# Pair attention with gated experts: operand preparation moved between engines, a new order of the opening, and no blank products

## The chip, the cores and the metric

The kernel runs on one core of a Trainium2 chip. The metric is the time of one execution on the device, in microseconds (us). Times inside an execution come from one profiled execution, counted from the start of its span.

## The reference, cut to what matters

64 sequences of 32 tokens with 512 channels, float32. Each sequence's token axis is mixed by one of 16 matrices, then comes causal attention, 32 query heads over 8 key heads of 16 channels, and two linear layers with low-rank experts. All of it is added to x.

```python
h  = einsum('bct,bcd->bdt', x, weights[condition])        # 32x32 mix per sequence
q, k, v = h @ Wq.T, h @ Wk.T, h @ Wv.T                    # rope on q and k
attn = softmax(qr @ kr.T / sqrt(16) + causal)
x1 = x + (attn @ v) @ Wo.T
# gated experts: top 2 of 8 per token, softmax of the two logits
c2 = x1 @ W.T + 2.0 * einsum('bter,bte,eor->bto', x1 @ A, gates, B)
out = x1 + c2 @ Wf.T + bias + sum_e w_e * ((c2 @ Af_e.T) @ Bf_e.T)
```

## The kernel before, in words

Two tiles of 128 tokens (4 sequences each) form a pair; there are 8 pairs (k = 0 to 7) and a tile is cut into two units for scores and softmax, four units a pair. Every engine has its own program, written out by hand: a `body(k)` for pairs 0 to 6 and a tail for the last. In `body(k)` the attention of pair k is done together with the projections of pair n = k + 1 and the output layers of pair p = k - 1. The order of the calls in each engine's program is the order of the work; semaphores tie the engines together.

Products in float32 accuracy are made from three faster products of a high and a low part (`split_product`, L940 to L946: high x high, high x low, low x high). The high part is a rounding copy, on ScalarE; the low part is the rest, a subtraction on VectorE (`low`, L603) or GpSimd (`subtract`, L289). So a tile goes TensorE, ScalarE, VectorE, TensorE: `mix` (L948), `mix_high` (L419), `mix_low` (L606, writes hT_lo), then `project_q` (L958) and `project_kv` (L969). Keys and queries are rotated by `rope_cosines`, `rope_sines` (L614, L626) and a sum on GpSimd (`rope_sum`, L302) or, for pair 0, VectorE (`rope_add`, L634), transposed by `transpose_qk` (L978), and split again by `k_high`, `q_high`, `k_low`, `q_low`. `k_blocks_high` and `k_blocks_low` spread keys over eight blocks. Of a unit: `scores` on TensorE, `add_mask` and `row_max` on VectorE, `shift` on GpSimd, `exps` on ScalarE, `row_sums` with the reciprocal on VectorE (L660 to L664), `normalise` on GpSimd, `probs_T` and `values` on TensorE. Then `output_projection`, `add_residual`, `x1_high`, `x1_low`, `output_layers`.

The gate of a tile: `choose_experts` (L707) makes logits, their largest, its indices, their conversion to float (`idxf`, L715) and two comparisons (L716, L717); `gate_exp` (L467) makes an exponential on ScalarE; `weigh_experts` (L719) makes the weights (`gates`, L727) and the gated hidden tile (L731). `gate_steps` counts these small steps. `transpose_gated` and `add_experts` use the result, `finish` adds the bias.

The second layer is folded into the first before use. `update_product(m)` (L1105, m = 0 to 3) multiplies low-rank factors, scaled by `scale_updates` (L774). `full_weight` adds the matrix that comes by DMA, `full_high` and `full_low` split it, and so do `w2b2_high` and `w2b2_low` with the first layer's matrix. `fused_product(m)` (L1116, m = 0 to 4, 12 products of 512 columns each) multiplies the two; `fused_weight`, `fused_high` and `fused_low` bring the result back into SBUF. The output projection of pair 0 is the first that needs room in the same PSUM banks, its output layers the first to read the fused matrix.

TensorE's program before: 20 blank products on a zeroed tile, then the wait for the constants, then `update_product(0)` and so on, with fused products 0 to 4 all in `body(0)`. The functions that the diff touches follow.

## Time and profile before

| | us |
|---|---|
| median of 3 runs (lowest, highest) | 323.68 (323.51, 323.69) |
| the profiled execution | 323.1 |
| its span | 321.3 |

The span is what the trace covers; the profiled execution's own time is the span and what lies around it. In a row of the trace the columns are: start in us, time in us, engine, line, operation, output and inputs by the program's names, shape, type, and how many instructions of that kind are merged. In square brackets stands the idle time of the engine just before, and what ended it. PE is TensorE, PEld its weight loads, DVE VectorE, ACT ScalarE, POOL GpSimd. Ends of matmuls are modelled. The name L944 stands for every split product.

### The profile page before, as it was taken

How to read it: one execution, taken by the hardware profiler on the slowest of the kernel's cores; microseconds unless marked ns; L12 is line 12 of the kernel's file. 1: busy time of each engine (PE TensorE's matmuls, PEld its weight loads, DVE VectorE, ACT ScalarE, POOL GpSimd, SP SyncE). 2: the span in 40 equal slices, each digit the busy share in tenths (PEclk: the TensorE clock that was granted, in tenths of full speed). 3: DMA queues.
4: the chain of work that ended last, by engine and by line, in shares of the span. 5: the costliest groups of instructions: out<-in, count | busy, mean ns of one | idle time of the engine just before them, and what ended most of it. 6: DMA issues, size and time to landing. Idle time of an engine off the chain costs nothing.

```text
span 321.3 us, 6149 instructions
## 1 busy us (share of the span) xinstructions
PE 304.2 (95%) x2164; PEld 271.1 (84%) x2164; DVE 224.2 (70%) x516; ACT 139.5 (43%) x343; POOL 154.1 (48%) x139
## 2 busy tenths in 40 slices
PE   7897999989999999999999999999999999899995
PEld 7575788768988898979897998889897988797995
DVE  1559877976579666867678757966676858865553
ACT  1547457154724543353626362454435361633210
POOL 1015558967634565345634663456635473553010
PEclk9999799999999999999999999999999999999999
DMA  7942320031004120413023210412040200403001
GB/s 279 411 162 36 146 53 3 11 108 29 25 9 141 44 44 0 114 39 85 1 51 99 50 38 6 143 43 46 0 117 0 51 1 10 114 0 100 35 33 66
DMA packets 33712, 22.03 MB, mean 69 GB/s; under 512 B 21650, under 2 KB 27922, under 8 KB 33298
## 3 DMA queue, kind: packets, MB, share of 16 engines
q1 hardware_dynamic: 32242, 16.12, 18.1%
q10 hardware_dynamic: 1440, 5.52, 4.4%
q8 instruction: 17, 0.28, 0.4%
q14 instruction: 13, 0.11, 0.1%
HBM read 16.39 MB, written 5.24 MB: 67 GB/s over the span
## 4 chain that ended last, share of the span: by engine, by line
PE 52%; DVE 33%; ACT 4%; POOL 4%; issue 3%; DMA 1%; SPq 1%; DVEq 0%
PE b_out L944 17%; PE b_qkv L944 15%; PE b_s L944 5%; DVE rowsum L662 4%; DVE gates L727 3%; DVE rope_cos L623 2%; DVE rope_sin L630 2%; PE b_mix L954 2%; PE b_po L1030 2%; DVE rowmax L658 2%; POOL wqkv_raw L295 2%; PE b_out L1101 2%; DVE idxf L715 2%; PE b_po L1014 2%; ACT Kbd_hi L441 2%
## 5 line engine op out<-in xcount | busy, mean ns | idle before, releaser
L295 POOL TENSOR_TENSOR wqkv_raw<-wqkv_raw,rowmax 128x512 f32<-128x512 f32 x32 | 33.7, 1053 | 54.4 <-DVE rowmax L658 54.4
L944 PE MATMUL b_out<-fw_hi,wfull_hi 128*128 128x324 f32 x208 | 50.0, 313 | 0.7 <-DVE wfull_hi L604 0.7
L300 POOL TENSOR_TENSOR wqkv_raw<-wqkv_raw,rowinv 128x512 f32<-128x512 f32 x32 | 34.7, 1083 | 32.6 <-DVE rowinv L664 32.6
L944 PE MATMUL b_qkv<-wqkv_hi,hT_hi 128*128 128x256 f32 (+1 forms) x120 | 42.2, 352 | 3.7 <-DVE hT_lo L604 3.1
L312 POOL TENSOR_TENSOR Kbd_lo<-kT_lo,const 128x512 fp32r<-128x512 f32 x32 | 33.1, 1055 | 21.7 <-DVE kT_lo L604 21.7
L455 ACT ACTIVATE wqkv_raw<-wqkv_raw 128x512 f32<-128x512 f32 x32 | 20.2, 631 | 51.8 <-POOL wqkv_raw L295 51.8
L944 PE MATMUL b_qkv<-wqkv_lo,hT_hi 128*128 128x256 f32 (+1 forms) x120 | 41.2, 343 | 0.0
L944 PE MATMUL b_qkv<-wqkv_hi,hT_lo 128*128 128x256 f32 (+1 forms) x120 | 41.1, 342 | 0.0
L441 ACT ACTIVATE Kbd_hi<-kT_hi,const 128x128 fp32r<-128x128 f32 x128 | 39.2, 394 | 0.0
L944 PEld LDWEIGHTS b_out<-fw_hi,wfull_hi 128*128 128x128 f32 x208 | 35.7, 188 | 1.7 <-DVE wfull_hi L604 1.0
L944 PE MATMUL b_out<-fw_lo,wfull_hi 128*128 128x324 f32 x104 | 32.2, 310 | 0.0
L662 DVE TENSOR_REDUCE rowsum<-wqkv_raw 128x16 f32<-128x512 f32 x32 | 21.8, 682 | 14.5 <-ACT wqkv_raw L455 14.3
L944 PEld LDWEIGHTS b_qkv<-wqkv_hi,hT_hi 128*128 128x128 f32 x120 | 22.9, 191 | 7.7 <-DVE hT_lo L604 4.9
L304 POOL TENSOR_TENSOR qk<-rope_cos,rope_sin 128x640 f32<-128x640 f32 x14 | 21.9, 1566 | 15.5 <-DVE rope_sin L630 15.5
L944 PE MATMUL b_out<-oT_hi,wo_hi 128*128 128x256 f32 x96 | 26.9, 280 | 0.5 <-DVE oT_lo L604 0.5
L944 PE MATMUL b_out<-oT_hi,wo_lo 128*128 128x256 f32 x96 | 26.8, 279 | 0.0
L944 PE MATMUL b_out<-oT_lo,wo_hi 128*128 128x256 f32 x96 | 26.8, 279 | 0.0
L944 PEld LDWEIGHTS b_qkv<-wqkv_hi,hT_lo 128*128 128x128 f32 x120 | 23.0, 192 | 2.9
L652 DVE TENSOR_TENSOR wqkv_raw<-b_s,const 128x512 f32<-128x512 f32 x32 | 21.8, 680 | 5.1 <-PE b_s L944 5.1
L944 PEld LDWEIGHTS b_qkv<-wqkv_lo,hT_hi 128*128 128x128 f32 x120 | 23.0, 192 | 2.1
L658 DVE TENSOR_REDUCE rowmax<-wqkv_raw 128x16 f32<-128x512 f32 x32 | 21.9, 684 | 0.9
L290 POOL TENSOR_TENSOR wfull_hi<-afbf_sb,wfull_hi 128x512 fp32r<-128x512 f32 x13 | 16.8, 1293 | 11.6 <-ACT wfull_hi L465 11.6
(194 smaller groups left out, 777.0 us busy)
## 6 DMA issues: line engine op xcount, KB each, us to landing
xt<-x_dram SPq DMA_DIRECT2D x16, 256.0 KB, 3.0
wfull<-xT_dram SPq DMA_DIRECT2D x8, 512.0 KB, 3.5
out_dram<-afbf_sb SPq DMA_DIRECT2D x16, 256.0 KB, 2.1
wqkv_raw<-wqkv_dram ACTq DMA_DIRECT2D x4, 384.0 KB, 6.7
w2b_raw<-w2b_dram ACTq DMA_DIRECT2D x1, 1280.0 KB, 8.2
afbf_sb<-afbf_dram ACTq DMA_DIRECT2D x1, 1024.0 KB, 5.0
wbd<-wcond_dram SPq DMA_DIRECT2D x64, 4.0 KB, 1.7
wfull<-wf_dram ACTq DMA_DIRECT2D x1, 1024.0 KB, 5.2
```

What stands on the lines that cost most here:

```text
L290: nc.gpsimd.tensor_tensor(dst, full, high.bitcast(F32), ALU.subtract).then_inc(signal, 1)
L295: nc.gpsimd.tensor_tensor(att[:, u % 2], att[:, u % 2], m, ALU.subtract).then_inc(sm["shifted"], 1)
L300: nc.gpsimd.tensor_tensor(att[:, u % 2], att[:, u % 2], r, ALU.mult).then_inc(sm["normed"], 1)
L304: nc.gpsimd.tensor_tensor(qk[:, :, :], rope_cos[:, :, :], rope_sin[:, :, :], ALU.add).then_inc(sm["roped"], 1)
L312: nc.gpsimd.tensor_tensor(Kbd_lo[:, t, heads, :], kT_lo[:, t, :].unsqueeze(1).broadcast_to(shape), group[:, heads].unsqueeze(2).broadcast_ ...
L441: last = nc.scalar.activation(Kbd_hi[:, t, g, :], kT_hi[:, t, :].bitcast(F32), ACT.Identity, scale=group[:, g:g + 1])
L455: nc.scalar.activation(att[:, u % 2], att[:, u % 2], ACT.Exp, scale=float(HD) ** -0.5).then_inc(sm["expd"], 1)
L652: nc.vector.tensor_tensor(att[:, u % 2], b_s[:, :].rearrange("p (g k) -> p g k", k=S), mask.unsqueeze(1).broadcast_to([P, 2 * HKV, S]), AL ...
L658: nc.vector.tensor_reduce(rowmax[:, u % 2, :], att[:, u % 2], AX.X, ALU.max).then_inc(sm["maxed"], 1)
L662: nc.vector.tensor_reduce(rowsum[:, u % 2, :], att[:, u % 2], AX.X, ALU.add).then_inc(sm["summed"], 1)
L727: step(nc.vector.scalar_tensor_tensor(out=gates[:, :], in0=second[:, :], scalar=gs[:, 1:2], in1=first[:, :], op0=ALU.mult, op1=ALU.add))
L944: last = nc.tensor.matmul(dst, a, b, start=(first and c == 0 and n == 0), stop=(final and c == len(chunks) - 1 and n == 2))
```

## The change

It has five parts.

1. TensorE's 20 blank products are gone, and so is the wait for the constants ahead of its first update product; the constants are waited for at `transpose_qk(0,0)` and loaded behind `load_tokens(0,0)`. The small factors `cw` are loaded first, and the update matrices in two halves, each with its own semaphore. Two update products stand ahead of the first `mix`.
2. The opening has a new order on all engines: `full_weight`, `full_low` and `w2b2_low` come sooner, `w2b2_low` 0 to 2 are on GpSimd (before: 2 and 3), `wo_low` 0 to 3 are on VectorE (before: 2 and 3, the others on GpSimd). `fused_product(0)` stands ahead of `scores(0,0)`, `fused_product(1)` behind `transpose_qk(0,1)`, 2 and 3 in `body(0)`, 4 in `body(1)`. `fused_product(0)` and `project_kv(0,0)` wait chunk by chunk.
3. The conversion to `idxf` moves from VectorE to ScalarE (in `gate_exp`), and the two comparisons into `weigh_experts`. The gated product is a function of its own, `gate_hidden`.
4. The reciprocal is taken out of `row_sums` as `row_inverses`, called behind `weigh_experts` where there is one.
5. `mix(n + 1, 0)` with its high and low part goes ahead of `transpose_qk(n, 1)`, `k_high`, `q_high`, `k_low`, `q_low`; in `body(6)` `output_layers(5,1,0)` goes ahead of `transpose_qk(7,1)`. In the tail `x1_low_last(p)` goes ahead of `row_sums(q,3)`, and `x1_high(p,1)` ahead of `exps(q,3)`.

The diff, cut:

```diff
@@ -21,7 +21,7 @@
...
-CHOOSE_STEPS, GATE_STEPS = 6, 9
+CHOOSE_STEPS, GATE_STEPS = 3, 8
@@ -37,7 +37,6 @@
...
-BLANK_PRODUCTS = 20
@@ -192,7 +192,6 @@
...
-            sp.dma_start(const[:, :], consts).then_inc(sm["const_in"], 16)
@@ -257,6 +256,7 @@
...
             load_tokens(0, 0)
+            sp.dma_start(const[:, :], consts).then_inc(sm["const_in"], 16)
@@ -355,25 +355,26 @@
...
                 k_blocks_low(n, 0)
-                normalise(k, 3)
-                if k == 0:
-                    fused_low(2)
-                    wo_low(1)
+                if k > 0:
+                    normalise(k, 3)
...
                     rope_sum(n, 1)
+                    if k == 0:
+                        normalise(k, 3)
...
                 if k == 0:
+                    fused_low(2)
...
+            w2b2_low(0)
+            w2b2_low(1)
             k_blocks_low(0, 0)
-            for c in range(C // 2, C):
-                pool.wait_ge(sm["w2b2_h"], c + 1)
-                subtract(w2b2_lo[:, c, :], w2b2_raw[:, c, :], w2b2_hi[:, c, :], sm["w2b2_l"])
+            w2b2_low(2)
@@ -393,8 +394,9 @@
...
         def _(act):
-            for dst, src in ((afbf_sb[:, :, :], afbf), (cw[:, 0:2, :], cs)):
-                act.dma_start(dst, src).then_inc(sm["update_in"], 16)
+            act.dma_start(cw[:, 0:2, :], cs).then_inc(sm["cw_in"], 16)
+            for e in range(2):
+                act.dma_start(afbf_sb[:, e::2, :], afbf[:, e::2, :]).then_inc(update_in[e], 16)
@@ -468,6 +470,8 @@
...
+                act.wait_ge(sm["gate_steps"], GATE_STEPS * (2 * p + t) + CHOOSE_STEPS)
+                nc.scalar.copy(idxf[:, :], idx8[:, 0:2]).then_inc(sm["gate_exp"], 1)
@@ -535,10 +538,10 @@
...
                     gate_exp(p, 1)
+                if pair(n + 1):
+                    mix_high(n + 1, 0)
...
                 q_high(n, 1)
-                if pair(n + 1):
-                    mix_high(n + 1, 0)
@@ -551,22 +554,23 @@
...
             value_copy(0, 0)
+            full_high(0)
+            full_high(1)
+            w2b2_high(0)
+            full_high(2)
             mix_high(0, 1)
-            w2b2_high(0)
             w2b2_high(1)
+            w2b2_high(2)
+            w2b2_high(3)
...
             q_high(0, 0)
+            full_high(3)
...
             value_copy(0, 1)
-            w2b2_high(2)
-            w2b2_high(3)
             mix_high(1, 0)
-            full_high(0)
-            full_high(1)
-            full_high(2)
...
             q_high(0, 1)
-            full_high(3)
+            fused_high(0)
@@ -660,6 +664,8 @@
...
+            def row_inverses(k, u):
@@ -711,21 +717,22 @@
...
-                step(nc.vector.max_index(idx8[:, :], top8[:, :], logits[:, :]))
-                step(nc.vector.tensor_copy(idxf[:, :], idx8[:, 0:2]))
+                count(nc.vector.max_index(idx8[:, :], top8[:, :], logits[:, :]))
+            def weigh_experts(p, t):
+                count, step = gate_counters(GATE_STEPS * (2 * p + t) + CHOOSE_STEPS)
+                dve.wait_ge(sm["gate_exp"], 2 * (2 * p + t) + 2)
...
-            def weigh_experts(p, t):
-                low_bank = output_banks(p, t)[0]
-                count, step = gate_counters(GATE_STEPS * (2 * p + t) + CHOOSE_STEPS)
-                dve.wait_ge(sm["gate_exp"], 2 * p + t + 1)
...
-                step(nc.vector.scalar_tensor_tensor(out=gates[:, :], in0=second[:, :], scalar=gs[:, 1:2],
-                                                    in1=first[:, :], op0=ALU.mult, op1=ALU.add))
+                count(nc.vector.scalar_tensor_tensor(out=gates[:, :], in0=second[:, :], scalar=gs[:, 1:2],
+                                                     in1=first[:, :], op0=ALU.mult, op1=ALU.add))
+            def gate_hidden(p, t):
+                low_bank = output_banks(p, t)[0]
+                dve.wait_ge(sm["gate_steps"], GATE_STEPS * (2 * p + t + 1))
@@ -792,11 +808,17 @@
...
                 row_max(k, 1)
+                if k == 0:
+                    fused_weight(1)
                 if k == 1:
-                    fused_weight(C)
+                    for c in range(1, C):
+                        wo_low(c)
...
                 row_sums(k, 1)
+                row_inverses(k, 1)
+                if k == 1:
+                    fused_weight(C)
@@ -805,39 +827,34 @@
...
                 row_max(k, 2)
-                if k == 0:
-                    fused_weight(0)
...
                 row_sums(k, 2)
+                row_inverses(k, 2)
...
                 if k == 0:
-                    fused_weight(1)
+                    fused_weight(2)
...
                     choose_experts(p, 0)
-                if k == 0:
-                    fused_weight(2)
                 row_sums(k, 3)
-                if k == 0:
-                    for c in range(C // 2, C):
-                        dve.wait_ge(sm["wo_h"], C)
-                        low(wo_lo[:, c, :], wo_raw[:, c, :], wo_hi[:, c, :], sm["wo_l"])
-                    dve.wait_ge(sm["a2r_h"], 1)
-                    low(fw_lo[:, :, 0:ROUT], a2r_sb[:, :, :], fw_hi[:, :, 0:ROUT], sm["a2r_l"])
...
                     weigh_experts(p, 0)
+                row_inverses(k, 3)
+                if pair(p):
+                    gate_hidden(p, 0)
...
                     rope_cosines(n, 1)
+                if pair(p):
+                    gh_low(p, 0)
+                if k in (0, PAIRS - 2):
                     rope_sines(n, 1)
-                if pair(p):
-                    gh_low(p, 0)
@@ -849,16 +866,21 @@
...
                 if k == 0:
+                    wo_low(0)
+                    router_low()
...
                     weigh_experts(p, 1)
+                row_inverses(n, 0)
+                if pair(p):
+                    gate_hidden(p, 1)
+                if pair(n + 1):
+                    mix_low(n + 1, 0)
...
                 q_low(n, 1)
-                if pair(n + 1):
-                    mix_low(n + 1, 0)
@@ -869,17 +891,21 @@
...
             mix_low(0, 0)
+            full_weight(0)
+            full_weight(1)
+            full_weight(2)
+            full_low(0)
...
             rope_add(0, 0)
-            full_weight(0)
+            full_low(1)
+            full_weight(3)
...
             q_low(0, 0)
-            full_weight(1)
-            full_weight(2)
-            w2b2_low(0)
-            w2b2_low(1)
+            full_low(2)
+            w2b2_low(3)
+            full_low(3)
@@ -888,12 +914,9 @@
...
             q_low(0, 1)
-            full_weight(3)
+            fused_weight(0)
             row_sums(0, 0)
-            full_low(0)
-            full_low(1)
-            full_low(2)
-            full_low(3)
+            row_inverses(0, 0)
@@ -903,24 +926,29 @@
...
             row_sums(q, 1)
+            row_inverses(q, 1)
...
             row_sums(q, 2)
+            row_inverses(q, 2)
...
             add_residual(p, 1)
+            x1_low_last(p)
             row_sums(q, 3)
-            x1_low_last(p)
+            row_inverses(q, 3)
...
             weigh_experts(p, 0)
+            gate_hidden(p, 0)
...
             weigh_experts(p, 1)
+            gate_hidden(p, 1)
@@ -971,12 +1001,18 @@
...
                     pe.wait_ge(sm["hT_l"], t + 1)
-                    pe.wait_ge(sm["wqkv_l"], C)
-                split_product(projected(n, t)[:, D:QKV], [(hT_hi[:, t, c], hT_lo[:, t, c], wqkv_hi[:, c, D:QKV],
-                                                 wqkv_lo[:, c, D:QKV]) for c in range(C)]).then_inc(sm["kv_done"], 1)
+                for c in range(C):
+                    if (n, t) == (0, 0):
+                        pe.wait_ge(sm["wqkv_l"], c + 1)
+                    last = split_product(projected(n, t)[:, D:QKV],
+                                         [(hT_hi[:, t, c], hT_lo[:, t, c], wqkv_hi[:, c, D:QKV], wqkv_lo[:, c, D:QKV])],
+                                         c == 0, c == C - 1)
+                last.then_inc(sm["kv_done"], 1)
...
                 pe.wait_ge(sm["roped"], 2 * n + t + 1)
+                if (n, t) == (0, 0):
+                    pe.wait_ge(sm["const_in"], 16)
@@ -1103,31 +1138,39 @@
...
             def update_product(m):
-                if m == 0:
-                    pe.wait_ge(sm["update_in"], 16 * 2)
-                    pe.wait_ge(sm["scaled"], 3)
...
                 for e in range(2):
+                    if m == 0:
+                        pe.wait_ge(update_in[e], 16)
+                        pe.wait_ge(sm["scaled"], 2 + e)
...
                 if m == 0:
-                    pe.wait_ge(sm["wfull_l"], C)
-                    pe.wait_ge(sm["w2b2_l"], C)
+                    pe.wait_ge(sm["wfull_sb"], C)
...
                 cols = slice(P * m, P * m + P)
-                last = split_product(b_out[m % 2][:, :], [(w2b2_hi[:, c, cols], w2b2_lo[:, c, cols], wfull_hi[:, c, :],
-                                                           wfull_lo[:, c, :]) for c in range(C)])
+                for c in range(C):
+                    if m == 0:
+                        pe.wait_ge(sm["wfull_l"], c + 1)
+                        if c < C - 1:
+                            pe.wait_ge(sm["w2b2_l_pool"], c + 1)
+                        else:
+                            pe.wait_ge(sm["w2b2_l"], 1)
+                    last = split_product(b_out[m % 2][:, :], [(w2b2_hi[:, c, cols], w2b2_lo[:, c, cols], wfull_hi[:, c, :],
+                                                               wfull_lo[:, c, :])], c == 0, c == C - 1)
...
                 scores(k, 1)
+                if k == 1:
+                    fused_product(4)
@@ -1138,11 +1181,9 @@
...
-                if k == 0:
-                    fused_product(0)
...
                 if k == 0:
-                    fused_product(1)
+                    fused_product(2)
@@ -1152,7 +1193,7 @@
...
                 if k == 0:
-                    fused_product(2)
+                    fused_product(3)
@@ -1171,46 +1210,39 @@
...
                     add_experts(p, 0)
-                if k == 0:
-                    fused_product(4)
-                    transpose_qk(n, 1)
-                elif k < PAIRS - 2:
+                if 0 < k < PAIRS - 2:
...
                     output_layers(p, 1, 1)
-                    transpose_qk(n, 1)
-                else:
-                    transpose_qk(n, 1)
-                    output_layers(p, 1, 0)
...
                     mix(n + 1, 0)
+                if k == PAIRS - 2:
+                    output_layers(p, 1, 0)
+                transpose_qk(n, 1)
...
-            pe.wait_ge(sm["zeroed"], 2)
-            blank = Vbd[:, 1, 0].rearrange("p h d -> p (h d)")
-            for _ in range(BLANK_PRODUCTS):
-                nc.tensor.matmul(b_o[:, 0:P], blank, blank, start=True, stop=True)
-            pe.wait_ge(sm["const_in"], 16)
             update_product(0)
+            update_product(1)
             mix(0, 0)
-            update_product(1)
+            update_product(2)
...
             mix(0, 1)
-            update_product(2)
+            update_product(3)
...
             mix(1, 0)
-            update_product(3)
+            fused_product(0)
...
             transpose_qk(0, 1)
+            fused_product(1)
```

## Rows read from the trace of the kernel before

**Rows 1.** The page, part 1: busy us, share of span, instructions.
```profile
...
PE 304.2 (95%) x2164; PEld 271.1 (84%) x2164; DVE 224.2 (70%) x516; ACT 139.5 (43%) x343; POOL 154.1 (48%) x139
```

**Rows 2.** Waits of PE: for whom; us in total, times, longest.
```profile
...
PE b_qkv L944 <- DVE hT_lo L604: 3.1, 6, 1.4
...
PE b_out L1091 <- DVE wqkv_raw L731: 0.8, 5, 0.2
PE b_qkv L983 <- POOL qk L304: 0.8, 2, 0.4
PE b_po L1014 <- POOL wqkv_raw L300: 0.8, 1, 0.8
PE b_out L944 <- DVE wfull_hi L604: 0.7, 1, 0.7
```

**Rows 3.** PE in order of time, 2 to 14 us: start, us, line, count.
```profile
...
2.59 1.70 PE L1196 MATMUL b_po<-Vbd 128*128 128x128 f32 x7
...
5.36 1.89 PE L1196 MATMUL b_po<-Vbd 128*128 128x128 f32 x14
...
8.32 1.88 PE L1112 MATMUL b_out<-afbf_sb 128*128 128x512 f32 x4
...
13.58 0.44 PE L944 MATMUL b_qkv<-wqkv_hi,hT_hi 128*128 128x256 f32 x1
```

**Rows 4.** The same for DVE and ACT, 6 to 14 us.
```profile
...
6.67 0.16 DVE L776 TENSOR_TENSOR cw<-cw 128x2 f32<-128x2 f32 x1 [6.67 <-DMA cw<-cs_dram]
...
11.02 0.83 ACT L412 CAST wqkv_hi<-wqkv_raw 128x768 fp32r<-128x768 f32 x1 [0.40 <-DMA wqkv_raw<-wqkv_dram]
```

**Rows 5.** Windows: length, busy us of each engine, granted clock (PEclk), DMA.
```profile
...
28.87:33.21 4.34, 1.77 (x12) 1.34 (x12) 4.30 (x7) 1.14 (x3) 1.66 (x2) 0.98 0.45 142
33.00:36.40 3.40, 3.19 (x8) 2.57 (x9) 2.15 (x6) 2.70 (x8) 2.86 (x4) 0.50 0.66 245
```

**Rows 6.** PE in order of time: the first product of pair 2.
```profile
...
69.00 0.50 PE L944 MATMUL b_qkv<-wqkv_hi,hT_hi 128*128 128x512 f32 x1 [1.42 <-DVE hT_lo L604]
```

**Rows 7.** POOL and DVE in order of time, 26 to 62 us.
```profile
...
26.56 3.10 POOL L290 TENSOR_TENSOR w2b_lo<-w2b_raw,w2b_hi 128x640 fp32r<-128x640 f32 x2 [1.51 <-ACT w2b_hi L417]
...
28.31 2.04 DVE L638 TENSOR_TENSOR qk<-rope_cos,rope_sin 128x640 f32<-128x640 f32 x1
...
58.43 1.57 DVE L604 TENSOR_TENSOR fw_lo<-a2r_sb,fw_hi 128x544 fp32r<-128x544 f32 x1
59.92 0.81 DVE L623 TENSOR_TENSOR rope_cos<-b_qkv,const 128x640 f32<-128x640 f32 x1
```

**Rows 8.** PE in order of time, 104 to 140 us: one period.
```profile
...
104.06 0.51 PE L944 MATMUL b_qkv<-wqkv_hi,hT_hi 128*128 128x512 f32 x1 [0.33 <-DVE hT_lo L604]
...
137.82 0.37 PE L944 MATMUL b_s<-Kbd_hi,QT_hi 128*128 128x256 f32 x1
...
139.13 0.50 PE L944 MATMUL b_qkv<-wqkv_hi,hT_hi 128*128 128x512 f32 x1 [0.34 <-DVE hT_lo L604]
```

**Rows 9.** The chain that ended last, 240 to 260 us: start, us, what.
```profile
...
244.32 3.07 PE b_qkv L944 x12
...
251.68 0.72 PE b_s L944 x6
```

**Rows 10.** Lines L715 and L727: durations in ns, least, median, most.
```profile
...
L715 DVE CAST idxf<-idx x16: 168/487/700, 89.1 to 313.2; 128x2 f32<-128x2 uint32 x16
...
L727 DVE SCALAR_TENSOR_TENSOR gates<-second,gs,first x16: 206/1010/1015, 91.2 to 314.0; 128x8 f32<-128x8 f32 x16
```

**Rows 11.** POOL and DVE in order of time, 101 to 102 us.
```profile
...
101.16 1.05 POOL L300 TENSOR_TENSOR wqkv_raw<-wqkv_raw,rowinv 128x512 f32<-128x512 f32 x1 [1.38 <-DVE rowinv L664]
101.22 1.01 DVE L727 SCALAR_TENSOR_TENSOR gates<-second,gs,first 128x8 f32<-128x8 f32 x1
```

**Rows 12.** PE and DVE in order of time, 271 to 275 us.
```profile
...
271.98 0.33 PE L983 MATMUL b_qkv<-const,qk 128*128 128x128 f32 x1 [0.40 <-POOL qk L304]
...
274.56 0.17 DVE L712 TENSOR_TENSOR logits<-b_out,wqkv_raw 128x8 f32<-128x8 f32 x1 [0.99 <-PE b_out L944]
```

46 lines of the change are left out of this document (26 added, 20 removed).

## The prediction

> **What bounds the kernel now.** I read the page first. TensorE is busy 95% of a span of 321.3 us [rows 1]. So TensorE is the bound, and almost nothing can be won but its idle time, its time at the lower clock, and what stands ahead of its first real product. The list of who waited for whom says what TensorE stood still for: VectorE's `hT_lo` in 6 waits, `gh` in 5, the rotated `qk` from GpSimd in 2, one normalised tile, one low part of x1 [rows 2]. In order of time these fall into three stretches, which I cost apart: the opening up to the first product of pair 2 at 69.00 us [rows 6]; five equal periods of 35.07 us, from one start of `project_q` to the next (104.06 to 139.13) [rows 8]; the last pair and the tail.
>
> **The change, part by part. The head.** The blanks fill TensorE from about 2 to 8 us. In 1.70 us 7 of their records run, later 14 in 1.89 us: TensorE starts at half rate (1.2 GHz) and is at 2.4 GHz by 5.4 us [rows 3]. The page prints the full clock there, but the spacing of the records contradicts it, and I go by the spacing. The first update product starts at 8.32 us and takes 1.88 us at the full clock [rows 3]. Without blanks it starts cold, as soon as half the update matrices are in. Today VectorE scales at 6.67 us, because `cw` is queued behind the whole 1 MB [rows 4]. With `cw` first and 0.5 MB behind it I estimate 5.2 us. Ahead of `project_kv(0,0)` TensorE then has three update products (1.88 us each less some 0.16 of overlap) and one `mix` (about 0.9), 6.1 us of full-clock work. If it is cold for the 3.4 us that the blanks needed from their start (2.0 to about 5.4) that costs half, 1.7 us, so it ends at 5.2 + 6.1 + 1.7 = 13.0 us. `project_kv` starts at 13.58 us now [rows 3], and cannot start sooner, because the last `wqkv` chunk lands at 11.02, and ACT's cast (0.83) [rows 4], VectorE's low part of the chunk and its `hT_lo` follow one another from there. The new order leaves these three in front of the product, so the per-chunk waits buy nothing. **Head: 0.** Bounds: -0.4 (now the second update product overlaps that start) to +1.7 (cold twice as long). `const` now goes behind eight queue entries of SP (four value loads and four `wbd` issues) and its first reader is at 18 us; moved onto ACT's queue is nothing. `wbd` lands a little earlier at best.
>
> **The opening, 13.6 to 69.0 us.** Between 28.87 and 33.21 us TensorE is busy 1.77 us of 4.34, so 2.6 idle; then it runs from 33.00 to 36.40 at a granted clock of 0.50 (1.2 GHz), busy for 3.2 us, half of which, 1.5, is lost [rows 5]. Later it waits 1.42 us for `hT_lo` of pair 2 [rows 6] and 0.9 in two short waits. In all some 6.5 us could be won. The new order places two of the five fused products (each 12 products of 512 columns like a `project_q`, which took 3.07 us with its restart [rows 9], so some 2.8) in front of `scores(0,0)` and behind `transpose_qk(0,1)`, where TensorE waited; the low parts they need are made from 14 us on, in a hole of VectorE. I take this part as won: 2.6 idle and 1.5 by the clock, 4.1. Against it: SBUF-to-SBUF work of VectorE beside GpSimd's. `rope_add` took 2.04 us where 0.8 is usual, since two `w2b_lo` of GpSimd (3.10 us, 1.55 each) ran until 29.66 [rows 7]. Three `w2b2_low` on GpSimd now lie beside `rope_add` and `full_low`; I charge 1.0 for that.
> The other end is `project_q(2,0)`. It needs `hT_lo` and `QT_lo` of VectorE, which come after rope, mask, bias and softmax work. VectorE got to `rope_cosines(1,1)` only at 59.92, after `wo_lo` and 1.57 us of `router_low` [rows 7]; TensorE's part of this body loses three fused products and gets one back ahead of `project_q(2,0)`, 5.6 us less. Walking both queues by these durations TensorE is ready for pair 2 at some 61 to 62 us and VectorE at 64 to 65: rope at 53, then the 9 us that lie today between 59.92 and 69.00, then `wo_low(0)` and `router_low` (1.3 us free, 3 beside GpSimd's `fused_low`). So VectorE decides: I take 65.0, **a gain of 4.0**. Bounds: 8.5 if the walk of TensorE decides, 1 if the charges for GpSimd double and the clock falls again.
> Body 1 gets three `wo_low` ahead of `row_sums(1,1)`, where VectorE now waits for the exponential of ScalarE, longer than their 2 us: 0. If that cover were gone, 2 us would stand ahead of the first `output_projection`.
>
> **Five periods.** VectorE's conversion to `idxf` has a median of 487 ns and a least of 168, the `gates` product 1010 and 206 [rows 10]. The reason is in the next pair of rows: GpSimd's normalise runs 101.16 to 102.21, `gates` 101.22 to 102.23 [rows 11]. The change takes the conversion to ScalarE (about 0.25 us, behind `gate_exp`, and `row_sums` of 0.7 us covers it on VectorE) and moves the reciprocal that starts normalise behind `gates`. That frees (487-168) + (1010-206) ns and the 168: 1.3 us of VectorE right before `hT_lo`. TensorE's gain is less: from the start of `scores` at 137.82 to that of `project_q` at 139.13 are 1.31 us [rows 8], where the six products of a `scores` take 0.72 [rows 9]: 0.6, of which the profile calls 0.34 idle. Ahead of `transpose_gated` it waits 0.16 (0.8 in 5) [rows 2]. Ahead of `transpose_qk` it waits for GpSimd's sum, 0.4 in the last pair [rows 12], some 0.3 in a period; `mix` now stands between. Sum 0.6 + 0.2 + 0.3, so **1.1 us a period, 5.5 in five**. Bounds: 0.4 (if q_low, now last, arrives as late) and 1.4. Normalise of a unit comes some 0.3 us later against its own past; `probs_T(k,3)` comes 8 us behind: free.
> The Trainium skill ("SBUF — State Buffer", Who interferes with whom) says that VectorE and GpSimd share one port pair, taken whole by whoever starts first, and that a VectorE operation with two SBUF inputs is among those that need it. The trace agrees: 1010 against 206 ns. It speaks against the opening of this change, where more such pairs meet; by the rule alone the charge would be a whole GpSimd operation, 1.55, for each meeting.
>
> **Last pair.** TensorE waits 0.40 for `qk` [rows 12], 0.8 for a normalised tile, 0.7 for x1's low part [rows 2]. `output_layers(5,1,0)` now goes ahead of `transpose_qk(7,1)`, so `logits`, for which VectorE stands 0.99 until 274.56 [rows 12], comes 1.2 us sooner; `kT_lo`, `Kbd_lo` and the softmax chain behind it some 1.0. The last x1 subtraction goes ahead of `row_sums(q,3)` and its wait for the exponential: the 0.7 goes with its restart, 1.0. **2.0 us**; bounds 0.8 and 2.8. The last eight gate chains lose a VectorE hop and gain one over ScalarE: 0.
>
> **Sum.** 0 + 4.0 + 5.5 + 2.0 = 11.5 us. The profiled execution took 323.1 us (span 321.3 and 1.8 around it), so 311.6; the median of the runs is 0.6 above the profiled one, so **312.2 us**.
>
> **Rivals.** (A) The wait only changes its name: in the periods TensorE also waits for `QT_lo`, which the change puts last in VectorE's queue. If VectorE's chain is as long as it was (weigh's small steps each exposed to GpSimd's sum), the periods gain 0.4 instead of 1.1: 312.2 + 3.5 = 315.7. For it: `hT_lo` and `QT_lo` simply trade places. Against: 1.3 us of work is off that queue. (B) The clock falls once more in the opening: TensorE may stand 3 us ahead of `project_q(2,0)`, and the trace shows that after the thin stretch of 28.87 to 33.21 us the clock fell to half for 3.4 us, 1.5 us lost [rows 5]: 313.7, and 315 if it falls twice. The Trainium skill ("TensorE: Matmul & The Clock Gate", The HAM clock gate) says that the throttled state is the default and that activity lifts it; the trace agrees with its first blanks (7 records in 1.70 us, then 14 in 1.89) [rows 3]. (C) TensorE decides the opening, VectorE keeps up: 4.0 becomes up to 8, 308.2. For: body 0 holds about 24 us of work for each of them. (D) Slower than before. Without blanks TensorE stays at 1.2 GHz deep into the opening, as each new wait interrupts the climb. Each us there costs half; to eat 11.5 us it takes 23 us more at the lower level, to about 32 us: beyond that the kernel is slower, at 325 if it lasts to 35 us. Against it: the work of the first 20 us is dense. (E) The reordering does nothing in the opening, as VectorE is full from 25 us on: 316.2.
>
> **Chances.** The sum as it stands 0.44; A 0.16; B 0.15; C 0.14; D 0.04; E 0.07. The range leaves out D and the far ends of E and C: 307.5 to 317. About 0.2% (0.65 us) is what a measurement of this kernel can tell from none. Faster 0.95, the same 0.01, slower 0.04.
>
> **What would show it.** Right: no half clock at 33 us; the first product of pair 2 near 65 us, preceded by a wait for VectorE; periods of 34.0 us; `gates` at 0.2 us; the first update product's records at half rate, and `project_kv(0,0)` still at 13.6. Wrong: pair 2 by 62 us (C), periods of 34.7 with a wait for `QT_lo` (A), a stretch at 0.50 in 60 to 70 us (B), low clock past 12 us (D).

## The result and the profile after

The changed kernel takes 315.74 us (median of 4 runs, 315.36 to 316.30) against 323.60 us before on the same chip: a ratio of 0.976, 95% interval 0.974 to 0.978. The forecast was 312.2 us, in a range of 307.5 to 317.0: right in its sign, 3.5 us too low. The profiled execution took 316.3 us with a span of 314.5 us; before, the span was 321.3. It is the slowest of the four executions of the changed kernel (the others have spans of 313.6, 313.6 and 314.3).

I divide the spans at three starts: `project_kv(0,0)` and the first products of pairs 2 and 7. The rows are in the order-of-time view of PE (start, us, engine, line, operation, tiles, idle time before it and who ended that). Of the kernel after:

```profile
6.66 2.04 PE L1147 MATMUL b_out<-afbf_sb 128*128 128x512 f32 x2 [6.66 <-DVE afbf_sb L787]
9.49 5.03 PE L1147 MATMUL b_out<-afbf_sb 128*128 128x512 f32 x6 [0.79 <-DVE afbf_sb L787]
14.36 1.05 PE L984 MATMUL b_mix<-wbd,xt 128*128 128x128 f32 x8
15.26 1.88 PE L1147 MATMUL b_s<-afbf_sb 128*128 128x512 f32 x4
16.82 0.43 PE L974 MATMUL b_qkv<-wqkv_hi,hT_hi 128*128 128x256 f32 x1
...
70.35 0.47 PE L974 MATMUL b_qkv<-wqkv_hi,hT_hi 128*128 128x512 f32 x1 [2.55 <-DVE QT_lo L608]
...
78.93 0.36 PE L974 MATMUL b_out<-oT_hi,wo_hi 128*128 128x256 f32 x1 [1.32 <-DVE oT_lo L608]
...
239.79 0.40 PE L974 MATMUL b_qkv<-wqkv_hi,hT_hi 128*128 128x512 f32 x1
```

`project_kv(0,0)` starts at 16.82 us where it was at 13.58 [rows 3], and pair 2 at 70.35 where it was at 69.00 [rows 6]: by that point the changed kernel is behind. The first product of pair 7 is at 239.79 (before 244.32, [rows 9]).

| stretch | before, us | after, us | gained | forecast |
|---|---|---|---|---|
| start to `project_kv(0,0)` | 13.58 | 16.82 | -3.24 | 0 |
| from there to the first product of pair 2 | 55.42 | 53.53 | 1.89 | 4.0 |
| from there to the first product of pair 7 | 175.32 | 169.44 | 5.88 | 5.5 |
| from there to the end | 76.98 | 74.71 | 2.27 | 2.0 |
| span | 321.3 | 314.5 | 6.8 | 11.5 |

One update product (four records at some 0.43 us) has moved from behind the first mark to ahead of it, so the first two lines belong together: -1.35 us up to pair 2. The loss of 3.24 is that of the slowest execution. In the experiments below the part behind `project_kv(0,0)` is the same within 0.2 us; if it is so here, the other three executions started `project_kv(0,0)` at 15.9 to 16.6 us and lost 2.3 to 3.0 (an estimate from their spans less 297.7).

In the steady part the profile shows no idle time of TensorE. The windows view (length, then busy us of PE, PEld, DVE, ACT, POOL, granted clock, DMA share, GB/s) says so of the kernel after:

```profile
60.00:71.00 11.00, 7.30 (x47) 5.62 (x46) 10.79 (x18) 5.09 (x14) 8.09 (x6) 1.00 0.31 86
71.00:80.00 9.00, 7.68 (x58) 6.73 (x57) 8.06 (x12) 2.88 (x6) 6.99 (x6) 1.00 0.05 11
80.00:240.00 160.00, 160.00 (x1218) 147.78 (x1218) 106.29 (x281) 74.83 (x198) 85.94 (x76) 1.00 0.21 56
```

In the last row PE is busy for 160.00 of 160.00 us; since the ends of products are modelled, gaps of a few tenths can hide in that (e8 below has one). In the first it works 7.30 of 11 us while VectorE is busy for 10.79: VectorE decides there.

What VectorE does in a period, ahead of `scores`, reads as forecast. DVE and POOL of the kernel after, in order of time:

```profile
136.03 0.20 DVE L730 SCALAR_TENSOR_TENSOR gates<-second,gs,first 128x8 f32<-128x8 f32 x1
136.15 0.24 DVE L670 RECIPROCAL rowinv<-rowsum 128x16 f32<-128x16 f32 x1
136.31 0.30 DVE L738 SCALAR_TENSOR_TENSOR wqkv_raw<-b_out,gs,gates 128x128 f32<-128x128 f32 x1
...
136.47 1.05 POOL L301 TENSOR_TENSOR wqkv_raw<-wqkv_raw,rowinv 128x512 f32<-128x512 f32 x1 [0.98 <-DVE rowinv L670]
```

`gates` takes 0.20 us where it took 1.01 beside normalise [rows 11], because normalise now starts 0.24 us after `gates` has ended. The period is 33.72 us (starts of `project_q` at 104.95, 138.67, 172.39, 206.09, 239.79), 1.35 less than 35.07 [rows 8]. The first interval, 70.35 to 104.95, is 34.60 and holds the wait of 1.32 us at 78.93.

### The profile page after: what moved, and what is told of

Same layout as the page of the kernel before. It is cut to its first block, busy times and chain, and to the rows that moved or that the text cites. A ratio compares the mean times of both kernels' runs of the same rounds, so it can differ in the third digit from the quotient of the medians.

```text
span 314.5 us, 6075 instructions
## 1 busy us (share of the span) xinstructions
PE 296.0 (94%) x2124; PEld 264.2 (84%) x2124; DVE 210.1 (67%) x501; ACT 141.4 (45%) x359; POOL 155.1 (49%) x138
## 3 DMA queue, kind: packets, MB, share of 16 engines
q10 hardware_dynamic: 1840, 5.52, 4.9%
## 4 chain that ended last, share of the span: by engine, by line
PE 71%; DVE 2%; POOL 1%; issue 0%; ACT 0%; DVEq 0%
PE b_out L974 26%; PE b_qkv L974 19%; PE b_s L974 7%; PE b_po L1066 4%; PE b_po L1050 4%; PE b_mix L984 3%; PE b_out L1136 2%; PE b_qkv L1021 2%; PE b_out L1134 1%; PE b_out L1126 1%; PE b_po L974 1%; PE b_qkv L1019 0%; PE b_mix L1066 0%; POOL wqkv_raw L301 0%; POOL wqkv_raw L296 0%
## 5 line engine op out<-in xcount | busy, mean ns | idle before, releaser
L301 POOL TENSOR_TENSOR wqkv_raw<-wqkv_raw,rowinv 128x512 f32<-128x512 f32 x32 | 33.6, 1051 | 26.5 <-DVE rowinv L670 26.4
L974 PE MATMUL b_qkv<-wqkv_hi,hT_hi 128*128 128x256 f32 (+1 forms) x120 | 40.8, 340 | 2.6 <-DVE QT_lo L608 2.6
L313 POOL TENSOR_TENSOR Kbd_lo<-kT_lo,const 128x512 fp32r<-128x512 f32 x32 | 34.0, 1083 | 1.4 <-DVE kT_lo L608 1.4
```

The lines of the kernel that those rows point to most:

```text
L301: nc.gpsimd.tensor_tensor(att[:, u % 2], att[:, u % 2], r, ALU.mult).then_inc(sm["normed"], 1)
L313: nc.gpsimd.tensor_tensor(Kbd_lo[:, t, heads, :], kT_lo[:, t, :].unsqueeze(1).broadcast_to(shape), group[:, heads].unsqueeze(2).broadcast_ ...
L974: last = nc.tensor.matmul(dst, a, b, start=(first and c == 0 and n == 0), stop=(final and c == len(chunks) - 1 and n == 2))
```

## The experiments

Every kernel here was run beside the kernel before on the same chip in five rounds; e9 has four runs. There were three chips, one for e1 to e4, one for e5 to e8, one for e9 to e12; the kernel before had a median of 323.1 us on each. The line of the changed kernel is the comparison above, where before had 323.60, so medians are up to 0.5 us apart from that alone, and the ratio is the safer comparison with it. One number sorts them: the span less the start of `project_kv(0,0)`. It is given as "rest".

| kernel | median, us | ratio [95%] | first update | `project_kv(0,0)` | rest |
|---|---|---|---|---|---|
| before | 323.1 | 1 | 8.32 | 13.58 | 307.7 |
| after | 315.74 | 0.976 [0.974, 0.978] | 6.66 | 16.82 | 297.7 |
| e1, blanks back | 315.87 | 0.978 [0.976, 0.979] | 8.94 | 15.88 | 297.5 |
| e2, old loads | 314.75 | 0.975 [0.973, 0.976] | 7.68 | 15.06 | 297.5 |
| e3, both | 314.33 | 0.973 [0.971, 0.974] | 8.51 | 14.40 | 297.6 |
| e10, one load behind `cw` | 315.01 | 0.974 [0.973, 0.976] | 7.45 | 16.00 | 297.6 |
| e7, e3 and filler products | 314.25 | 0.973 [0.972, 0.974] | 8.68 | 14.57 | 297.5 |
| e4, steady parts alone | 315.43 | 0.975 [0.974, 0.976] | 8.15 | 13.97 | 299.7 |
| e8, reciprocal first | 317.93 | 0.985 [0.983, 0.986] | 6.20 | 16.45 | 299.5 |
| e9, old place of `mix` | 318.67 | 0.987 [0.986, 0.989] | 6.78 | 16.45 | 299.6 |
| e5, three steps moved | 314.73 | 0.973 [0.972, 0.975] | 6.45 | 14.69 | 296.5 |
| e11, e2 and e5 | 312.91 | 0.968 [0.967, 0.970] | 7.47 | 16.49 | 295.6 |
| e6, e3 and e5 | 311.75 | 0.966 [0.964, 0.967] | 8.41 | 14.30 | 295.6 |
| e12, e6 and one order more | 310.76 | 0.962 [0.961, 0.964] | 7.94 | 13.83 | 294.8 |

The last three columns are of one profiled execution each, the median is of all. The head differs between executions of the same code up to there: from 14.69 to 16.82 us in e5, e9, e8 and the kernel after, from 15.06 to 16.49 in e2 and e11. The rest of kernels with the same code behind the head differs by 0.2 us at most (after, e1, e2, e3, e10). So small differences are read from "rest", and medians say what they are worth.

### The head: e1, e2, e3, e10

My theory at this point: the head lost 3.2 us through three things, the cold TensorE, the update matrices that land later, and the `wqkv` chunks that land later. e1 puts the blanks back:

```
+            pe.wait_ge(sm["zeroed"], 2)
+            for _ in range(20):
+                nc.tensor.matmul(b_o[:, 0:P], blank, blank, start=True, stop=True)
             update_product(0)
             update_product(1)
```

> The changed kernel (315.74 us) with the 20 blank products put back ahead of update_product(0), nothing else. Theory T: of the 3.2 us by which project_kv(0,0) starts later (16.82 against 13.58), about 1.0 is the cold clock of the update products (the six records from 9.49 take 5.03 us) and 2.3 is the late landing of the wqkv chunks (13.37 against 11.02). With blanks the six records take 2.6 us, and then wqkv decides: project_kv at 15.8, total 314.7. Rival U: the cold clock is all of it: project_kv near 13.6 and total 312.5. Rival V: VectorE sets the whole opening: total stays within 0.3 of 315.7, though project_kv starts sooner.

e2 undoes the new order of the loads, one transfer of 1 MB and then `cw`:

```
-            act.dma_start(cw[:, 0:2, :], cs).then_inc(sm["cw_in"], 16)
-            for e in range(2):
-                act.dma_start(afbf_sb[:, e::2, :], afbf[:, e::2, :]).then_inc(update_in[e], 16)
+            act.dma_start(afbf_sb[:, :, :], afbf).then_inc(update_in[0], 16)
+            act.dma_start(cw[:, 0:2, :], cs).then_inc(sm["cw_in"], 16)
```

> The changed kernel with the loads of the update matrices as before: one transfer of 1 MB, then cw; everything else as changed, no blanks. T: the last wqkv chunk lands at 11.0 again, the first update product starts near 7.3 us, later than now, is cold for 3 to 6 us, project_kv starts at 15.0 to 15.5, total 314.2. U: no gain or worse, since the cold products start later: 315.7 to 316.5. V: within 0.3 of 315.7.

e3 is both edits.

> Both: the blanks and the loads as before, under the new order of everything else. T: project_kv at 13.6 to 13.9 as before the change, 3.0 us sooner than changed, and all of it reaches the end: 312.7. U: as with blanks alone. V: within 0.3 of 315.7, the first product of pair 2 still near 70 us.

e1: `project_kv(0,0)` at 15.88, as theory T has it, but the median did not move (315.87, which is rival V's). The head of the profiled execution is 0.94 us shorter and its rest is the same (297.5), so not VectorE but longer heads in the other executions would explain it; they have no trace, and this is not shown. e2: 15.06 and 314.75, near the expected 314.2. e3: 14.40 where 13.6 to 13.9 would have been the head of before; 314.33, not 312.7. Part of that is the third update product: from the first one to `project_kv(0,0)` it is 5.26 us before (13.58 less 8.32) and 5.89 in e3. The heads of e1 and e2, PE in order of time, first e1:

```profile
8.94 3.60 PE L1147 MATMUL b_out<-afbf_sb 128*128 128x512 f32 x8
12.38 1.05 PE L984 MATMUL b_mix<-wbd,xt 128*128 128x128 f32 x8
13.27 1.88 PE L1147 MATMUL b_s<-afbf_sb 128*128 128x512 f32 x4
15.88 0.39 PE L974 MATMUL b_qkv<-wqkv_hi,hT_hi 128*128 128x256 f32 x1 [0.73 <-DVE hT_lo L608]
```

and e2:

```profile
7.68 5.09 PE L1146 MATMUL b_out<-afbf_sb 128*128 128x512 f32 x8 [7.68 <-DVE afbf_sb L786]
12.61 1.05 PE L983 MATMUL b_mix<-wbd,xt 128*128 128x128 f32 x8
...
15.06 0.44 PE L973 MATMUL b_qkv<-wqkv_hi,hT_hi 128*128 128x256 f32 x1
```

The eight products of 512 columns take 3.60 us in e1, behind the blanks, and 5.09 in e2 without them; in the kernel after six of them take 5.03. At the upper level of the clock (2.4 GHz) eight take 3.4 (12.38 less 8.94), at the lower one (1.2 GHz) twice that, 6.8. With TensorE at the upper level all the way, `project_kv(0,0)` follows the first update product by 5.89 us in e3, e6, e7 and e12 alike (14.40 less 8.51, 14.30 less 8.41, 14.57 less 8.68, 13.83 less 7.94). What stands above 5.89 is lost: 1.49 in e2, 2.66 in e10, 3.13 in e11, all with one load, and 2.35 in e5, 3.78 in e9, 4.36 in e8 and 4.27 in the kernel after, with the split one. Of the 4.27, 1.12 is the wait for the second half of the matrices (two products at 0.85 us each, twice 0.43, end at 8.37, and the next starts at 9.49; by the modelled ends the profile calls 0.79 of it idle). The same wait is 1.2 in e9, 2.0 in e8 and absent in e5, where the second half landed sooner. So without blanks the lower clock costs 1.5 to 3.2 us, and the amount differs between executions of the same code: e2 and e11 have 1.49 and 3.13. The Trainium skill ("TensorE: Matmul & The Clock Gate", The HAM clock gate) says that the throttled state is the default and that activity lifts it; the trace agrees, eight first products in 5.09 to 6.72 us against 3.4.

In e1 the blanks push the first update product to 8.94, and then `project_kv` waits 0.73 for `hT_lo`: that is the third thing, the late `wqkv` chunk. Which part of the new loads delays it is what e10 asks: one transfer of 1 MB, but with `cw` still ahead.

> The changed kernel with the 1 MB of the update matrices in one transfer, but with cw still queued ahead of it, and no blanks. It tells what delayed the wqkv chunks. Theory S (the split into two strided halves, packets of 2048 bytes instead of 8192, lowers the rate): the last wqkv cast starts at 11.0 to 11.5 us as in e2_whole, first update product at 7.5 to 7.8, project_kv(0,0) at 15.0, median 314.7. Rival W (the small cw in front is what delays all the rest): last wqkv cast at 12.5 or later, project_kv(0,0) at 16 or later, median 315.7.

The cast of the last chunk (ACT in order of time) starts at 13.37 in the kernel after, 13.40 in e1, 11.22 in e10, 11.09 in e2, 11.02 before [rows 4]. So in these profiles the split delays it by 2.15 us and `cw` in front does nothing: theory S, for the loads. Over all profiles the cast starts at 12.11 to 13.92 with the split load (e5 and e8 are the ends) and at 10.48 to 11.22 with the whole one, so the delay is there each time, but its size is not fixed. Theory S's forecast of 15.0 for `project_kv(0,0)` failed (16.00), because TensorE was at the lower clock for longer than in e2 (the eight products took 6.26 us). The page's part on DMA queues shows the split: before (first line) and after.

```profile
q10 hardware_dynamic: 1440, 5.52, 4.4%
```

```profile
q10 hardware_dynamic: 1840, 5.52, 4.9%
```

The same 5.52 MB go in 400 packets more. The windows of before and of after show the rate (last column, GB/s):

```profile
4.00:6.00 2.00, 2.00 (x13) 2.00 (x12) 0.00 (x0) 1.28 (x1) 0.00 (x0) 1.00 0.94 360
6.00:8.00 2.00, 2.00 (x21) 2.00 (x20) 1.04 (x3) 0.01 (x1) 0.00 (x0) 1.00 1.07 416
```

```profile
4.00:6.00 2.00, 0.00 (x0) 0.00 (x0) 0.00 (x0) 1.25 (x1) 0.00 (x0) 1.00 0.89 252
6.00:8.00 2.00, 1.34 (x2) 0.50 (x2) 0.49 (x1) 0.04 (x1) 0.00 (x0) 1.00 1.01 325
```

The DMA engines are as busy as before (0.89 against 0.94) and move 252 GB/s instead of 360. From 6 to 8 us all five profiles with the split load have 314 to 347 GB/s, all nine with the whole one 384 to 416; from 4 to 6 us they have 222 to 360 (the 360 is e8) and 347 to 413. Two halves that are each contiguous in memory were not tried, so what part the stride has and what part the smaller packets is open. And VectorE can scale the first half only at 6.03 us, where `cw`, queued behind the whole 1 MB, was there at 6.67 [rows 4].

### What the opening and the head are worth together: e4

e4 is the kernel before with the steady parts of the change alone: the gate chain (`idxf` on ScalarE, reciprocals behind `gates`), `mix` ahead of `transpose_qk` with the parts that belong to it, and the order of the last pair. Opening, loads and blanks are those of before.

> The kernel before with parts 3, 4 and 5 of the change alone (idxf on ScalarE, comparisons behind it, reciprocal behind gates, mix ahead of transpose_qk, the order of the last pair); opening, loads and blanks as before, save that in body 0 too mix goes ahead of transpose_qk and the reciprocal stays next to row_sums. T: the periods (35.07 to 33.72) and the tail (2.3) gain 5.9 + 2.3 less what the first period had from the opening: 315.5, the same as the whole change, so the opening's reordering, its loads and the missing blanks together are worth nothing. Rival W: the periods gain only because the opening brings VectorE ahead: 319 or more.

Measured 315.43, 0.975 [0.974, 0.976], against 0.976 [0.974, 0.978] of the whole change: theory T. The opening, the loads and the blanks taken out are together worth nothing that these runs can tell. In parts they are not nothing: the rest is 299.7 in e4 and 297.7 after, so the reordered opening gains 2.0 us behind the head, and the new head loses 2.85 (16.82 less 13.97) in the profiled executions. e3 has the loads and the blanks of e4 and the new opening, on the same chip: it is 1.1 us faster by the medians and 1.7 by the profiled spans (312.0 against 313.7). That is what the reordered opening is worth alone.

### What a period is made of: e8, e9

e8 puts each reciprocal right behind its row sum again, ahead of `gates`:

```
                 row_sums(k, 3)
+                row_inverses(k, 3)
                 if pair(p):
                     weigh_experts(p, 0)
-                row_inverses(k, 3)
```

The second place, `row_inverses(n, 0)` and `weigh_experts(p, 1)`, is edited in the same way, so both gates of a period are concerned.

> The changed kernel with each reciprocal directly behind its row_sums again, ahead of weigh_experts; all else as changed. Theory P (GpSimd's normalise blocks gates): gates is back at 1.0 us, VectorE's QT_lo, which now ends 0.3 us ahead of its use, comes 0.5 us late, the period goes from 33.72 to about 34.2, the total to 318.2. Rival Q (TensorE is the bound in the periods and VectorE has room): gates may take 1.0 us, but the period stays within 0.1 of 33.72 and the total within 0.6 of 315.7.

Measured 317.93; periods of 34.06 us (104.85, 138.91, 172.95, 206.98, 241.02). DVE and POOL of e8 in the same place:

```profile
135.58 0.25 DVE L670 RECIPROCAL rowinv<-rowsum 128x16 f32<-128x16 f32 x1
...
136.19 0.79 DVE L730 SCALAR_TENSOR_TENSOR gates<-second,gs,first 128x8 f32<-128x8 f32 x1
...
135.91 1.05 POOL L301 TENSOR_TENSOR wqkv_raw<-wqkv_raw,rowinv 128x512 f32<-128x512 f32 x1 [0.45 <-DVE rowinv L670]
```

`gates` starts 0.28 us after normalise and ends 0.02 after it: it is 0.79 long instead of 0.20. Nothing else was edited, so this is the contention itself. The Trainium skill ("SBUF — State Buffer", Who interferes with whom) says that such a VectorE operation and GpSimd share a port pair that is held exclusively; the trace agrees, 0.79 against 0.20 us. It costs 0.34 us a period, less than the 0.59 that each of the two `gates` of a period loses; the remainder must lie in time that VectorE had to spare, which is argued and not shown. PE in order of time shows where it arrives, ahead of `project_q`, and that the profile calls none of it idle (e8 first, then the kernel after):

```profile
138.51 0.28 PE L974 MATMUL b_s<-Kbd_hi,QT_lo 128*128 128x256 f32 x1
138.91 0.47 PE L974 MATMUL b_qkv<-wqkv_hi,hT_hi 128*128 128x512 f32 x1
```

```profile
138.55 0.28 PE L974 MATMUL b_s<-Kbd_hi,QT_lo 128*128 128x256 f32 x1
138.67 0.40 PE L974 MATMUL b_qkv<-wqkv_hi,hT_hi 128*128 128x512 f32 x1
```

0.40 us against 0.12 from the last product of `scores` to the first of `project_q`: 0.28 of the 0.34.

e9 undoes the other part: in bodies 1 to 5 `transpose_qk(n,1)` is ahead of `mix(n+1,0)` again, and `k_high`, `q_high`, `k_low`, `q_low` ahead of the two parts of `mix`.

> The changed kernel with one part of its steady order undone: in bodies 1 to 5 transpose_qk(n,1) stands ahead of mix(n+1,0) again, and k_high, q_high, k_low, q_low ahead of the high and low parts of mix. Theory P (mix served as cover for GpSimd's sum of the rotated qk; without it TensorE waits some 0.3 to 0.4 us ahead of transpose_qk in each period, which the profile of the kernel before showed): periods 34.0 to 34.1 us instead of 33.72, median 317.2 to 317.6. Rival Q (VectorE's shorter gate chain alone sets the period, and the order of mix and transpose_qk is worth nothing): periods 33.7, median 315.7. With e8 (reciprocals ahead of the gates: 34.06) it tells how the 1.35 us of a period divide.

Periods of 34.10 us (104.92, 139.02, 173.12, 207.22, 241.33), 0.38 more, as theory P has it. The median, 318.67, is 1.1 above its expectation, but the profiled execution took 317.8 and was the fastest of the four: by its periods 315.7 + 1.9 = 317.6. Where the other executions took 0.6 to 1.8 us more is not shown; they have no trace. PE of e9, in order of time:

```profile
135.52 0.33 PE L1023 MATMUL b_qkv<-const,qk 128*128 128x128 f32 x1 [0.17 <-POOL qk L305]
136.12 1.06 PE L988 MATMUL b_mix<-wbd,xt 128*128 128x128 f32 x8
```

From the first of the 24 products ahead to the transpose are 3.87 us, where `mix` follows them after 3.55 in the kernel after: 0.32 us, of which the profile calls 0.17 a wait for `qk`. So of 1.35 us a period the place of `mix` gives 0.38 and the place of the reciprocals 0.34; the 0.63 left are the conversion on ScalarE and what the parts give only together. These were not separated.

By place, however, all of it can be read. The starts of TensorE's products in the period up to 139.13 before and up to 138.67 after, each taken from the start of its `project_q`, give: 0.37 for `mix` and `transpose_qk` (from the last output product to `probs_T` 1.95 us before, 1.58 after, 1.96 in e9), 0.60 around `project_q` (0.50 ahead of it and 0.10 in its first product), and 0.38 ahead of the two `transpose_gated` (0.16 and 0.22), which wait for what the gate chain makes.

### The opening: e5, e7, e11, e6, e12

VectorE in order of time, the kernel after, in the 3.5 us for which GpSimd makes two low parts (last row, POOL):

```profile
58.50 0.82 DVE L627 TENSOR_TENSOR rope_cos<-b_qkv,const 128x640 f32<-128x640 f32 x1 [1.14 <-ACT vst L429]
...
63.00 1.35 DVE L608 TENSOR_TENSOR wo_lo<-w2b_raw,wo_hi 128x512 fp32r<-128x512 f32 x1
64.27 1.81 DVE L608 TENSOR_TENSOR fw_lo<-a2r_sb,fw_hi 128x544 fp32r<-128x544 f32 x1
66.00 1.26 DVE L703 CAST idsf<-ids 128x16 f32<-128x16 int32 x1
...
69.52 0.68 DVE L608 TENSOR_TENSOR QT_lo<-b_qkv,QT_hi 128x512 fp32r<-128x512 f32 x1
...
63.76 3.48 POOL L291 TENSOR_TENSOR fw_lo<-wfull,fw_hi 128x512 fp32r<-128x512 f32 x2
```

The first row is `rope_cosines(1,1)`. `wo_low(0)`, `router_low` and `language_biases` stand ahead of `row_sums(1,0)` and take 4.9 us (63.00 to 67.89) while TensorE waits for `QT_lo`. e5 moves them to where VectorE waits:

```
                 row_max(k, 2)
+                if k == 0:
+                    language_biases()
+                if k == 1:
+                    router_low()
...
                 row_inverses(k, 3)
+                if k == 0:
+                    wo_low(0)
...
-                    wo_low(0)
-                    router_low()
-                    language_biases()
```

> The changed kernel with three steps of VectorE taken out of the stretch between o_low(0,0) and row_sums(1,0): language_biases goes into the wait ahead of row_sums(0,2), wo_low(0) behind the reciprocal of unit (0,3), router_low into body 1. Theory L: these three (63.00 to 67.8 us, stretched by GpSimd's two fused_low) are what makes TensorE wait 2.55 us for QT_lo at 70.35 us; without them the first product of pair 2 starts at 67.7, with no wait above 0.5, and the total is 312.9. Rival M: the chain of the softmax (exponential of unit (1,0) at 63.83, its sum, the reciprocal) decides: the wait stays above 1.5 us and the total above 314.5.

The wait of 2.55 us is gone, and pair 2 starts at 67.55 with no wait at all, as theory L has it. But the median is 314.73, 1.0 better (0.9 by the ratios, whose intervals overlap), not 2.8: the time is rival M's. The rest is 1.2 us shorter. PE's waits in e5, in order of time:

```profile
58.70 0.39 PE L978 MATMUL b_s<-Kbd_hi,QT_hi 128*128 128x256 f32 x1 [0.86 <-POOL Kbd_lo L313]
60.96 0.33 PE L1023 MATMUL b_qkv<-const,qk 128*128 128x128 f32 x1 [0.37 <-POOL qk L305]
...
63.40 0.66 PE L1070 MATMUL b_po<-wqkv_raw,Vbd 128*64 128x128 f32 x8 [0.78 <-DVE oT_lo L608]
...
75.70 0.35 PE L978 MATMUL b_out<-oT_hi,wo_hi 128*128 128x256 f32 x1 [0.95 <-DVE oT_lo L608]
```

and the one for `qk` in the kernel after:

```profile
61.79 0.33 PE L1019 MATMUL b_qkv<-const,qk 128*128 128x128 f32 x1 [0.85 <-POOL qk L305]
```

New are the first, 0.86 for `Kbd_lo`, and the third, 0.78 for `oT_lo`; the waits for `qk` and ahead of the output projection were there and became shorter (0.85 to 0.37, 1.32 to 0.95). And this execution lost 0.8 us early, when the first `full_weight` waited 1.69 us for its matrix from the DMA queue. In e6 and e11, with the old loads, it did not wait, and the rest is 295.6, 2.0 less than with the three steps in place (297.6 in e3). The old loads do not rule it out: in e12, whose head is the shortest, the same wait is 1.44 us.

e7 asks what the clock does there. In six of the eight profiles with the long wait ahead of pair 2 the clock falls behind it. Windows of e2:

```profile
60.00:68.50 8.50, 5.71 (x35) 4.27 (x35) 8.36 (x14) 5.09 (x14) 6.50 (x5) 1.00 0.37 107
68.60:72.00 3.40, 3.40 (x8) 2.75 (x9) 3.37 (x5) 0.63 (x1) 2.18 (x2) 0.50 0.02 5
72.00:76.00 4.00, 4.00 (x33) 3.48 (x33) 3.06 (x5) 1.27 (x3) 3.79 (x4) 1.00 0.00 0
```

TensorE works 5.71 of 8.50 us and then has a granted clock of 0.50 (1.2 GHz) for 3.4 us. In the kernel after and in e1 the same wait is followed by no fall. e7 is e3 with ten products that nobody reads in the place of the wait:

```
                     fused_product(4)
+                    for _ in range(10):
+                        nc.tensor.matmul(b_out1[:, 0:P], ident, ident, start=True, stop=True)
```

> The kernel of the run before with loads and blanks (314.33 us, its five runs 1.6 us apart), with ten more blank products behind fused_product(4), in the place where TensorE waits 2.55 us for QT_lo. They take some 2 us of that wait and delay nothing. Theory K: some executions lose up to 1.7 us to a stretch at 0.50 that follows this wait (67.55 to 70.97 us in its profile), others do not; with the wait filled none does: median 313.3, runs within 0.5 us of each other, no stretch at 0.50 near 70 us. Rival N: the spread comes from the loads at the head: median and spread stay, 314.3 and over 1 us.

The fall is gone, and the median is 314.25 against 314.33: no gain, where theory K had one. The time that the lower clock takes is time that TensorE would have waited a little later, in the kernel after 1.32 us for `oT_lo` at 78.93; e2, with the fall, has no such wait, and its rest is the same 297.5; in e7, without the fall, the wait is back (1.30 us). The scatter of the runs became smaller (0.8 us between the ends instead of 1.6), which with five runs each may be chance.

e11 and e6 put e5's edit on the old loads, without and with blanks.

> e6_best without its 20 blank products: the 1 MB in one transfer ahead of cw, and language_biases, wo_low(0), router_low moved away from project_q(2,0). It prices the blanks where VectorE's wait ahead of pair 2 no longer hides them. Theory H (the head's 0.7 us, project_kv(0,0) at 15.0 instead of 14.3, reaches the end once that wait is gone): median 312.4 to 312.6. Rival (the blanks are worth nothing there either): 311.8.

> All that the runs so far point to: the changed kernel with the loads as before, the blanks, and the three relocated steps. If the pieces add (2.4 us of the head, 2.6 of the wait, and up to 1 us of clock), 310.7. If the head's gain is hidden again behind VectorE, 312.5.

e6: 311.75 us; e11: 312.91. e6 lies between its two forecasts (310.7 and 312.5). Here the blanks are worth 1.2 us by the medians, more than the 0.7 of theory H; e3 and e2 differ by 0.4, in scatter of 1.3 to 1.6. The two kernels ran on different chips, and the intervals of their ratios just touch. The rests are equal, 295.6; in the profiled executions the head differs by 2.19 (16.49 against 14.30), but that of e11 is its slowest. Of e6's waits the longest behind pair 2 is 0.95 us for `oT_lo` ahead of the first output projection (ahead of pair 2 it has 0.88 for `Kbd_lo` and 0.78 for `oT_lo`). The kernel after has it too, 1.32, and shows how it comes about. VectorE, then ScalarE:

```profile
71.44 3.59 DVE L608 TENSOR_TENSOR wo_lo<-w2b_raw,wo_hi 128x512 fp32r<-128x512 f32 x3
...
75.83 0.63 DVE L775 COPY wfull<-b_out 128x512 f32<-128x512 f32 x1
77.36 0.82 DVE L627 TENSOR_TENSOR rope_cos<-b_qkv,const 128x640 f32<-128x640 f32 x1 [0.91 <-issue]
78.11 0.68 DVE L608 TENSOR_TENSOR oT_lo<-b_po,oT_hi 128x512 fp32r<-128x512 f32 x1
```

```profile
76.49 0.62 ACT L487 CAST bc_hi<-wfull 128x512 fp32r<-128x512 f32 x1 [2.79 <-DVE wfull L775]
77.02 0.26 ACT L429 COPY vst<-b_qkv 128x128 f32<-128x128 f32 x1
```

`fused_weight(C)` (75.83) now stands behind `row_sums(1,1)`, ScalarE waits 2.79 us for it with `fused_high(C)`, `value_copy` stands behind that, and `rope_cosines` behind the copy. So `oT_lo` is late although VectorE stands still for 0.91 us just ahead. e12 lets ScalarE make `oT_hi` and VectorE `oT_lo` first, in body 1 alone (the old places keep them for the other bodies):

```
 act:            if k == 1:
+                    o_high(p, 1)
                     fused_high(C)
 dve:
+                if k == 1:
+                    o_low(p, 1)
                 rope_cosines(n, 0)
```

> e6_best, and in body 1 alone o_high(0,1) ahead of fused_high and value_copy on ScalarE, o_low(0,1) ahead of rope_cosines on VectorE, which stands idle 0.91 us there. In e6_best TensorE waits 0.95 us for this oT_lo ahead of the first output_projection (74.47). Theory V (the wait is real and nothing stands behind it): it goes, output_projection starts at 73.4 to 73.7, median 310.8 to 311.0. Rival (it turns into a wait for qk or kT_lo in the same body): no such wait, but the next project_q at its old distance, median 311.7.

310.76 us, ratio 0.9622 [0.961, 0.964], as theory V has it: the wait is gone, the projection starts at 73.17, and the first products of pairs 2 and 7 are 167.76 us apart instead of 168.89. Pair 2 itself comes 0.3 us later behind the head than in e6, so the rest is 0.8 less and not 1.1. This is the fastest kernel here, 5.0 us below the changed one (4.5 by the ratios). The three `wo_low` are where they were (3.59 us), so the wait was not their doing alone. Of the page, busy us and share of the span for e12:

```profile
PE 298.4 (97%) x2164; PEld 269.1 (87%) x2164; DVE 209.8 (68%) x501; ACT 141.7 (46%) x359; POOL 154.9 (50%) x138
```

## Why the prediction was right or wrong

**The bound and the three stretches: right.** TensorE was the bound, and what was won is its idle time.

**The forecast as a whole.** 315.74 lies in the range, and the sign and most of the gain were right, but partly by luck. By stages the forecast missed the profiled execution by 4.7 us (3.24 + 2.11 too much for the first two, 0.38 + 0.27 too little for the last two; 316.3 against 311.6). The medians show only 3.5, because the sum took the median as 0.6 above the profiled execution, and here it is 0.56 below it.

**The head: wrong, 3.24 us lost where 0 was forecast,** outside its own bound of 1.7. The sum was 5.2 + 6.1 + 1.7 = 13.0. The terms measured 6.66 for the first update product, 5.89 for the work (taken from the heads with blanks), 1.12 for a wait that the sum did not have, and 3.15 for the lower clock. First, the 5.2 took half of the data to come in less time, and the split moved the data at 252 GB/s where the whole moved at 360; over four executions of this head the first product starts at 6.20 to 6.78. Second, the first half feeds only half of the first product, so TensorE starts, and then waits for the other. Third, the time at the lower clock was taken from the blanks (they started at 2 us and TensorE was at full rate by 5.4), and here it was nearly all of the eight products (3.15 us lost of at most 3.4; 1.5 to 3.1 in the other profiles without blanks). The upper bound, +1.7, was "cold twice as long"; it lacked the late data. The step "the order leaves the three in front, so the per-chunk waits buy nothing" held, and hid that the chunk itself would come 2.35 us later; e1 shows that this becomes the bound as soon as TensorE is at the upper clock.

**The opening: right in its mechanism, 1.9 where 4.0 was forecast.** VectorE decides at `project_q(2,0)`, as said. Measured from the later head, the first product of pair 2 is at 70.35 - 3.24 = 67.1, not 65.0. The walk from `rope_cosines(1,1)` on was right: forecast 12 us (53 to 65), measured 11.85 (58.50 to 70.35), with the three steps at 4.9 us where the two low parts were charged 3 and `language_biases` was in the 9 us that were kept. Its start was wrong: 58.50 - 3.24 = 55.3, not 53. The row shows that VectorE came to it out of a wait of 1.14 us for a ScalarE copy of TensorE's result, and ahead of that out of two waits of 1.8 us for exponentials. The forecast had let VectorE's queue run through to 53 without the products it waits for.

**Five periods: right.** The stretch gave 5.88 us where 5.5 was forecast. Four of its intervals give 1.35 each where 1.1 was forecast, and the first, with its wait for `oT_lo`, gives 0.5. The split was 0.6 ahead of `project_q`, 0.2 ahead of `transpose_gated` and 0.3 for `mix`; measured by place it is 0.60, 0.38 and 0.37, so what was undercounted is that `transpose_gated` waits twice a period. e9 gives 0.38 for `mix`, and e8 shows 0.34 for the place of the reciprocals alone. Rival A, the wait that changes its name to `QT_lo`, did not come: `QT_lo` ends at 138.42 (137.74 + 0.68, DVE of the kernel after), and TensorE goes on at 138.67 without a wait.

**Three `wo_low` in body 1: not free, and not in the sum.** They take 3.59 us instead of 2, beside GpSimd's shift and `Kbd_lo`. The exponential that was to cover them is done at 73.69 (73.06 + 0.63, ACT), and `row_sums(1,1)` starts at 74.95, so some 1.3 us stand uncovered. That is not the whole of the 1.32 us ahead of the first output projection: `fused_weight(C)` and `fused_high(C)`, moved behind `row_sums(1,1)` and the exponential in the same part of the change, hold up `value_copy` and `rope_cosines`, and e12 removes the wait with the `wo_low` in place. The forecast had named the place and a price of 2 us without cover, and had not named this path. No run has the `wo_low` alone elsewhere, so the shares are open.

**The last pair: right,** 2.27 for 2.0. PE's remaining waits there are 0.61 for the sum of the residual and 0.31 for normalise.

**Rival B, the clock falls again ahead of pair 2:** it does, in six of eight profiles with the long wait, though not in that of the changed kernel, and costs nothing that e7 or the rests can show. The fall at 33 us, which the forecast counted as won, is gone (granted clock 1.00 from 28 to 40 us). Rival E had the right time, 316.2, for the wrong reason: the opening did gain behind its head, and the head ate it.

## What to carry to other kernels

Ask of each transfer that is cut into pieces what its packets become, and of each product that may start sooner whether all it reads comes sooner: here 1 MB in two strided halves came later as a whole, and filler products that keep TensorE at its upper clock were worth some 1.2 us once less behind them hid it, and 0.4 or nothing before. On an engine that paces a stretch, move what is not due (three steps, 4.9 us, in front of the one result that TensorE waited for) into that engine's own waits; each such move uncovered the next wait, so read the profile again behind each. Small two-input operations of VectorE should not start beside a long GpSimd operation: ordering two reciprocals behind `gates` gave 0.34 us a period.

## What the runs showed of the hardware

- The length of TensorE's start at the lower clock differs between executions: with the same code up to there, eight first products took 5.09 us in one profile and 6.72 in another. This moves the whole kernel, since the rest of five kernels with the same code behind the head is the same within 0.2 us.
- While a load of 1 MB in two strided halves (400 more packets) was under way, the DMA engines moved 314 to 347 GB/s from 6 to 8 us in five profiles, and 384 to 416 in nine with the whole load, about as busy (0.86 to 1.04 against 1.01 to 1.07).
- A VectorE operation with two inputs of 8 columns (`gates`) takes 0.20 us alone, 0.79 started 0.28 us behind a GpSimd operation of 1.05 us (e8), 1.01 started 0.06 behind it [rows 11]: it ends within 0.02 us of that operation.
- 3.4 us at the lower clock (1.7 us of work lost) left the end where it was: the rest is 297.5 and 297.6 in e2 and e3 with the fall, 297.5 in e1 and e7 without it.
